# Transposing half of the last unit's probabilities with VectorE and moves, and a new order of the last programs of a graph attention kernel

### Which function is being tuned?

```python
def attention(x, mask, Wq, bq, Wk, bk, Wv, bv, Wo, bo):
    scale = 1.0 / math.sqrt(32)                      # 16 heads of 32
    q, k, v = heads(x @ Wq + bq), heads(x @ Wk + bk), heads(x @ Wv + bv)
    scores = jnp.einsum('bhqd,bhkd->bhqk', q, k) * scale
    scores = jnp.where(mask[:, None] == 0, -jnp.inf, scores)
    out = jnp.einsum('bhqk,bhkd->bhqd', jax.nn.softmax(scores, axis=-1), v)
    return out.transpose(0, 2, 1, 3).reshape(b, s, 512) @ Wo + bo

result = layernorm(x + attention(x, adj, Wq, bq, ...))   # x (128, 128, 512) float32, adj (128, 128, 128) int32
```

### Which lines change?

The first two batches of the last unit, and all of unit 14, take the way of the earlier units: GpSimd, VectorE's blocks, DMA. Only batches 2 and 3 of the last unit are still transposed on TensorE. GpSimd takes over the low parts of the last rows. The stores of the last batches are issued from the sync queue alone. The programs of all engines behind unit 13 are put in a new order.

```diff
             return [(g, c) for g in range(2, NG) for c in range(KC)
                     if u == (KC - 1 + min(c, 2) if g == 2 else KC * (g - 1) - 2 + c)]
-        def t_count(u, i):
-            return GB * (u - FIRST_T) + i + 1
+        def by_blocks(u, i):
+
+            return u < LAST or i < GB // 2
+
+        def t_count(i):
+            return i - GB // 2 + 1
...
             def store(b):
-                sp.wait_ge(normed, b + 1 if b < FINAL else FINAL + (b - FINAL) // 2 + 1)
+                if b < FINAL:
+                    sp.wait_ge(normed, b + 1)
+                else:
+                    sp.wait_ge(normed if b % 2 else final_normed, (FINAL if b % 2 else 0) + (b - FINAL) // 2 + 1)
                 sp.dma_start(out[b], row_cells(b)).then_inc(rows_stored[row_slot(b)], 16)
...
-            store(FINAL - 1)
-            for b in range(FINAL + 1, NB, 2):
+            move_blocks(LAST, 0)
+            for b in range(FINAL - GB, FINAL):
+                store(b)
+            for b in (FINAL, FINAL + 1, FINAL + 3, FINAL + 2):
                 store(b)
...
+            def rows_low(b):
+                pool.wait_ge(rows_hi_ready, b - FINAL + 1)
+                hi, lo = row_parts(b)
+                nc.gpsimd.tensor_tensor(lo, row_cells(b), hi.bitcast(F32),
+                                        ALU.subtract).then_inc(rows_lo_ready, 1)
...
+            for b in range(FINAL - 1, NB):
+                add_bo(b)
+            normalise(LAST, 0)
+            normalise(LAST, 1)
+            rows_low(FINAL)
+            rows_low(FINAL + 1)
             inverse_deviation(FINAL - 2)
+            rows_low(FINAL + 2)
+            rows_low(FINAL + 3)
             inverse_deviation(FINAL - 1)
             final_scales(FINAL)
             final_scales(FINAL + 2)
...
+                cut = TOK if u < LAST else TOK // 2
+                last = nc.scalar.activation(
+                    k_all[:, u % 2, :cut].rearrange("p (i b r) -> p i b r", b=P // BLK, r=BLK),
+                    kq_bank[:, :cut].rearrange("p (i r b) -> p i b r", b=P // BLK, r=BLK),
+                    ACT.Identity, bias=bias(K, c))
+                if cut < TOK:
+                    last = nc.scalar.activation(k_all[:, u % 2, cut:], kq_bank[:, cut:],
+                                                ACT.Identity, bias=bias(K, c))
+                last.then_inc(k_ready, 1)
...
-            for b in range(FINAL, NB):
-                rows_high(b)
             oT_high(LAST - 2)
             exps(LAST, 0)
-            probsT_out(LAST - 1, 0)
-            probsT_out(LAST - 1, 1)
             exps(LAST, 1)
-            probsT_out(LAST - 1, 2)
-            probsT_out(LAST - 1, 3)
+            rows_high(FINAL)
+            rows_high(FINAL + 1)
+            exps(LAST, 2)
             oT_high(LAST - 1)
-            exps(LAST, 2)
             exps(LAST, 3)
-            for i in range(GB):
-                probsT_out(LAST, i)
+            rows_high(FINAL + 2)
+            rows_high(FINAL + 3)
+            probsT_out(LAST, 2)
+            probsT_out(LAST, 3)
             oT_high(LAST, 0)
             oT_high(LAST, 1)
             for b in range(FINAL, NB, 2):
                 final_result(b)
-                act.wait_ge(final_normed, (b - FINAL) // 2 + 1)
-                act.dma_start(out[b], row_cells(b)).then_inc(rows_stored[row_slot(b)], 16)
...
+                inverse_sums(u, 0)
                 masked_scores(u, 3)
                 maxima(u, 3)
                 residual_of(u, A)
                 statistics_of(u, A)
                 if u <= KC + 1:
                     oT_low(u - 2)
-                if u < FIRST_T:
-                    inverse_sums(u, 1)
-                    turn(u, 0)
+                inverse_sums(u, 1)
+                turn(u, 0)
+                if u < LAST - 1:
                     result_of(u - 1, B)
-                    inverse_sums(u, 2)
-                    turn(u, 1)
-                    residual_of(u, B)
-                    inverse_sums(u, 3)
+                inverse_sums(u, 2)
+                turn(u, 1)
+                residual_of(u, B)
+                inverse_sums(u, 3)
+                if u < LAST - 1:
                     result_of(u, A)
-                    turn(u, 2)
-            normalise(LAST - 1, 0)
-            normalise(LAST - 1, 1)
-            result_of(LAST - 2, B)
-            residual_of(LAST - 1, B)
-            normalise(LAST - 1, 2)
-            normalise(LAST - 1, 3)
-            result_of(LAST - 1, A)
+                turn(u, 2)
             oT_low(LAST - 2)
             masked_scores(LAST, 0)
             maxima(LAST, 0)
             masked_scores(LAST, 1)
+            turn(LAST - 1, 3)
+            masked_scores(LAST, 2)
+            masked_scores(LAST, 3)
             maxima(LAST, 1)
+            maxima(LAST, 2)
+            maxima(LAST, 3)
+            inverse_sums(LAST, 0)
+            residual(FINAL - 1)
+            inverse_sums(LAST, 1)
             statistics_of(LAST - 1, B)
-            residual(FINAL - 1)
-            masked_scores(LAST, 2)
-            maxima(LAST, 2)
-            masked_scores(LAST, 3)
-            maxima(LAST, 3)
+            turn(LAST, 0)
+            turn(LAST, 1)
+            normalise(LAST, 2)
+            oT_low(LAST - 1)
+            normalise(LAST, 3)
             moments_of(FINAL - 1)
             mean_and_variance(FINAL - 1)
-            result_of(LAST - 1, B)
-            normalise(LAST, 0)
-            oT_low(LAST - 1)
-            for b in range(FINAL, NB):
-                rows_low(b)
-            normalise(LAST, 1)
-            result(FINAL - 1)
-            normalise(LAST, 2)
-            normalise(LAST, 3)
+            for b in range(FINAL - GB, FINAL):
+                result(b)
             oT_low(LAST, 0)
             oT_low(LAST, 1)
             for b in range(FINAL, NB):
...
             def probs_transposed(u, i):
-                pe.wait_ge(late_ready, t_count(u, i))
-                if u == FIRST_T and i < 2:
-                    pe.wait_ge(*filled_before(LAST, i))
-                else:
-                    pe.wait_ge(pT_ready, t_count(u, i) - 2)
+                pe.wait_ge(late_ready, t_count(i))
+                pe.wait_ge(*filled_before(LAST, i % 2))
                 for j in range(HC):
                     last = nc.tensor.transpose(pT_bank[i % 2][:, j * S:(j + 1) * S],
...
-                    if u < FIRST_T:
+                    if by_blocks(u, i):
                         pe.wait_ge(moved[i // 2], 64 * (u + 1))
                     else:
-                        pe.wait_ge(pT_ready, t_count(u, i))
+                        pe.wait_ge(pT_ready, t_count(i))
                     for j in range(HC):
                         h = HC * c + j
-                        right = (probsT_blocks()[:, i // 2, :, i % 2, j, :] if u < FIRST_T
+                        right = (probsT_blocks()[:, i // 2, :, i % 2, j, :] if by_blocks(u, i)
                                  else probsT[:, HC * i + j, :])
...
             output_projection(FINAL - 1)
-            probs_transposed(LAST - 1, 0)
-            probs_transposed(LAST - 1, 1)
             pe.wait_ge(o_lo_ready, LAST - 1)
             output_projection(FINAL, None, (0, 1))
-            probs_transposed(LAST - 1, 2)
-            probs_transposed(LAST - 1, 3)
+            pe.wait_ge(masked, GB * NU)
+            output_projection(FINAL + 1, None, (0, 1))
+            output_projection(FINAL + 2, None, (0, 1))
             attention_out(LAST - 1)
-            pe.wait_ge(masked, GB * NU)
-            for b in range(FINAL + 1, NB):
-                output_projection(b, None, (0, 1))
-            for b in range(FINAL, NB):
-                output_projection(b, None, (2,))
-            probs_transposed(LAST, 0)
-            probs_transposed(LAST, 1)
+            output_projection(FINAL + 3, None, (0, 1))
+            output_projection(FINAL, None, (2,))
+            output_projection(FINAL + 1, None, (2,))
+            probs_transposed(LAST, 2)
+            output_projection(FINAL + 2, None, (2,))
+            probs_transposed(LAST, 3)
+            output_projection(FINAL + 3, None, (2,))
             add_rows(FINAL)
-            probs_transposed(LAST, 2)
-            probs_transposed(LAST, 3)
             attention_out(LAST, 0)
-            attention_out(LAST, 1)
             for b in range(FINAL + 1, NB):
                 add_rows(b)
+            attention_out(LAST, 1)
             for b in range(FINAL, NB):
                 output_projection(b, None, (3,))
```

More of the change, by code:

```diff
@@ L53, in gnn_attention @@
     LAST = NU - 1
-    FIRST_T = LAST - 1
     BLK = 32
@@ L320, in _ @@
                     load_rows(u + 1)
-                if o_batch(u - 1, A) is not None:
+                if u < LAST - 1 and o_batch(u - 1, A) is not None:
                     store(o_batch(u - 1, A))
-                if u <= FIRST_T:
-                    move_blocks(u - 1, 0)
+                move_blocks(u - 1, 0)
                 for g, c in splits_x(u - 1):
```

(66 more changed lines are left out.)

### What did one profiled run look like?

One profiled execution on the slowest core, in us unless ns is written; L12 is line 12 of the kernel. 1 busy time (PEld: TensorE's weight loads), 2 busy tenths in 40 slices (PEclk: granted clock), 3 DMA queues, 4 the chain that ended last, 5 costly groups with the idle time before them and its releaser, 6 DMA issues.

```text
span 237.0 us, 5415 instructions; the slowest of 8 cores (236.2 to 237.1 us)
## 1 busy us (share of the span) xinstructions
PE 224.8 (95%) x1860; PEld 181.0 (76%) x1860; DVE 188.3 (79%) x356; ACT 165.0 (70%) x624; POOL 123.1 (52%) x143
## 2 busy tenths in 40 slices
PE   7699999999999999999999999999999999999970
PEld 7578787778887878787887878787878878776750
DVE  2448899958797969997987769997977769899572
ACT  4567999886977967658493948567493938877412
POOL 1050634774747678756467466836267469412021
PEclk9999999999999999999999999999999999999997
DMA  6999452199756664486655535262459416111104
GB/s 145 294 292 336 134 122 59 35 210 290 187 127 157 161 163 141 138 210 174 162 136 143 118 83 124 99 142 86 93 140 243 105 33 147 44 48 44 44 3 178
DMA packets 27964, 33.14 MB, mean 140 GB/s; under 512 B 3232, under 2 KB 19616, under 8 KB 27936
## 3 DMA queue, kind: packets, MB, share of 16 engines
q1 hardware_dynamic: 27648, 32.26, 51.6%
q10 hardware_dynamic: 288, 0.52, 0.6%
HBM read 13.90 MB, written 4.19 MB: 76 GB/s over the span
## 4 chain that ended last, share of the span: by engine, by line
PE 87%; DVE 3%; DMA 3%; ACT 3%; issue 1%; ACTq 1%; SPq 1%; POOL 1%; POOLq 0%
PE pT_bank L858 35%; PE kq_bank L858 33%; PE scores L921 7%; PE oy_bank L954 6%; DMA probsT<-xT 3%; PE scores L858 3%; PE oy_bank L858 2%; ACT probs L516 1%; ACT probsT L524 1%; PE pT_bank L932 1%; ACTq L620 1%; PE scores L994 1%; ACT rows L543 1%; DVE moments L712 1%; DVE probs L682 1%
## 5 line engine op out<-in xcount | busy, mean ns | idle before, releaser
L516 ACT ACTIVATE probs<-probs,neg_max 128x128 f32<-128x128 f32 x256 | 99.1, 393 | 7.7 <-DVE neg_max L655 7.7
L380 POOL TENSOR_TENSOR probs<-probs,inv_sum 128x512 f32<-128x512 f32 x56 | 59.4, 1065 | 73.8 <-DVE inv_sum L667 73.7
L516 ACT ACTIVATION_READ_ACCUMULATOR probs<-probs,neg_max 128x1 f32 x256 | 49.3, 193 | 0.0
L655 DVE TENSOR_REDUCE neg_max<-probs 128x4 f32<-128x512 f32 x64 | 43.9, 686 | 2.2
L647 DVE TENSOR_TENSOR probs<-scores,mask_add 128x512 f32<-128x512 f32 x64 | 43.1, 673 | 1.5 <-PE scores L921 1.5
L674 DVE STREAM_TRANSPOSE turned_probs<-probs 128x512 f32<-128x512 f32 x56 | 38.8, 693 | 2.7 <-POOL probs L380 1.9
L490 ACT ACTIVATE k_all<-kq_bank,bias_cols 128x512 f32<-128x512 f32 x16 | 11.0, 687 | 32.1 <-PE kq_bank L858 32.0
L858 PE MATMUL kq_bank<-xT_hi,wk_hi 128*128 128x512 f32 x64 | 26.6, 416 | 2.0 <-DVE xT_lo L632 1.9
L858 PE MATMUL pT_bank<-wv_hi,xT_hi 128*128 128x512 f32 x64 | 25.4, 397 | 0.0
L858 PE MATMUL kq_bank<-xT_lo,wk_hi 128*128 128x512 f32 x64 | 25.2, 394 | 0.0
L858 PE MATMUL pT_bank<-wv_lo,xT_hi 128*128 128x512 f32 x64 | 25.0, 391 | 0.0
(11 more groups left out here) (127 smaller groups left out, 437.3 us busy)
## 6 DMA issues: line engine op xcount, KB each, us to landing
probsT<-turned_probs SPq DMA_DIRECT2D x112, 128.0 KB, 2.7
rows<-x SPq DMA_DIRECT2D x16, 256.0 KB, 4.3
result<-rows SPq DMA_DIRECT2D x14, 256.0 KB, 2.2
x_raw<-xT SPq DMA_DIRECT2D x8, 256.0 KB, 3.4
probsT<-xT SPq DMA_DIRECT2D x4, 256.0 KB, 5.1
adj_in<-adj SPq DMA_DIRECT2D x16, 64.0 KB, 5.0
probs<-Wv SPq DMA_DIRECT2D x4, 256.0 KB, 8.0
rows<-xT SPq DMA_DIRECT2D x4, 256.0 KB, 8.3
```

The source lines that it names most:

```text
L380: nc.gpsimd.tensor_tensor(probs[two][:, heads(i), :], probs[two][:, heads(i), :], inv_sum[:, two, heads(i)].unsqueeze(2).broadcast_to([P, ...
L516: last = nc.scalar.activation(probs[two][:, h, :], probs[two][:, h, :], ACT.Exp, bias=neg_max[:, two, h:h + 1], accum_out=exp_sum[:, two, ...
L655: nc.vector.tensor_reduce(neg_max[:, two, heads(i)], probs[two][:, heads(i), :], axis=AX_X, op=ALU.max, negate=True).then_inc(max_ready, 1)
```

### What were the times without the change?

| | |
|---|---|
| time, median of 3 runs | 239.77 us (239.57 to 240.36) |
| profiled execution: its own time, its span | 238.87 us, 237.1 us |
| spans of the 8 cores | 236.2 to 237.1 us |
| TensorE busy | 224.8 us, 95% |
| VectorE, ScalarE, GpSimd busy | 79%, 70%, 52% |
| TensorE idle, 212 to 218 us | 0.76 us |
| TensorE idle, 224 to 230 us | 0.53 us |
| granted TensorE clock, 200 to 230 us | 1.00 |

### What was expected?

TensorE was taken to bound the stretch from the last unit's scores to its last matmul. 239.8 us less 1.7 for TensorE ending earlier and 0.8 for the stores gave 237.3 us, between 235.8 and 239.0.

### Faster or slower?

Run time went down by 0.67%.

The changed kernel took 238.3 us at the median (237.91 to 238.71, 4 runs) against 239.84 us for the kernel before on the same chip: a ratio of 0.9933, 95% interval 0.9909 to 0.9958. It is faster by 1.5 us. Run once more beside the experiments it took 237.3 us against 239.42 us, a ratio of 0.9921 (0.9901 to 0.9942).

The account below looks back on a forecast made before the run.

Parts of the forecast that it names:

- 24 transposes, about 3.2 us of TensorE's work: Last unit's scores to last matmul: removing 24 of 32 transposes takes about 3.2 us off TensorE, not all coming back.
- It idles only about 1.3 us: Kernel before, last unit's scores to its last matmul: TensorE idles only about 1.3 us at full granted clock.
- 2.8 us of waiting: Changed tail: TensorE waits 2.8 us where 1.3 stood, 1.5 more, so it ends about 1.7 us earlier.
- the halves of the last unit: Last unit on TensorE: its halves add 0.2 us to the three predicted waits.
- I count 0.8 us: After the last matmul: stores on the sync queue start the second scaling 1.1 us earlier, four issues return part; 0.8 us gained.
- The strongest way to slower: GpSimd's longer program delays VectorE's low part of the last output and TensorE, 3.5 us more, giving 240.8 us; slower 0.07.

### Why the forecast of a faster kernel held, and where its terms missed

The forecast was 237.3 us, 2.5 us under the kernel before, with a range of 235.8 to 239.0. Measured were 238.3 us against 239.84 us, and 237.3 us against 239.42 us when run again, so it came out 1.5 and 2.1 us faster and not 2.5. That the second time equals the forecast to the tenth is luck, as the kernel before was 0.4 us faster there too and errors of both signs met in the sum. The direction and the range held; four terms of the sum were mis-sized, and one loss was not in it.

The main cause of the measured outcome is work taken off TensorE, which is the limit from the last unit's scores to the last matmul. That stretch fell from 23.86 to 21.54 us on the median core. With 24 transposes put back into the changed kernel, and nothing else altered, it grew to 23.25 us and the kernel took 238.47 us instead of 237.3. So 1.7 of the 2.3 us are the transposes. The other 0.6 us belong to the rest of the tail's change, its new order and fewer copies: with as many transposes as before TensorE had no wait left, where it had idled 0.76 us, 0.71 of it until ScalarE had copied transposed probabilities. Neither the order nor the copies were tried apart.

**"24 transposes, about 3.2 us of TensorE's work": the size was off.** The forecast added the rows' durations, 1.03 to 1.11 us for each eight. The next matmul starts 0.79 us after the first of the eight; with a slower restart behind them that is 0.88 us, 2.6 us for 24. The Trainium skill, "TensorE: Matmul & The Clock Gate", section "Step-by-step: what each phase is for", says that the drain of one matmul overlaps the filling of the next, so that a stream costs less than the single latencies. The trace agrees: one transpose's row lasts 272 ns, and eight of them start within 0.79 us, 99 ns each.

**"It idles only about 1.3 us" before: the size was off.** From the last scores to the last matmul it was 0.76 us. The other 0.53 us came from a window that ended at 230 us, behind the last matmul, whose row ends at 229.47 us; that was no wait.

**"2.8 us of waiting" after: this step failed most.** The forecast followed the programs and named three waits: 0.6 us until the masked scores are out of their banks, 0.7 for the last move of unit 14, and 1.3 for VectorE's low part of unit 14's output; 0.2 more went to the halves of the last unit. Only the last wait came, 0.83 us instead of 1.3. On core 2 of the changed kernel, whose last scores start at 207.07 us, VectorE was done with masking at 212.39 us and TensorE used the first of these banks at 212.44 without idling; it came to the attention of unit 14 at 215.41 us and did not idle there either, though that was close, as the transfers of that unit's moves went on until between 215.2 and 215.4 us. Nor did it idle at the halves of the last unit, but to split them cost work: from start to start they held it 0.57 and 0.58 us, where unit 14 in one piece held it 1.01. The two errors pull against each other: about 0.6 us too much work taken off, about 1.4 us too much waiting added. The forecast gave the stretch 1.7 us, it got 2.3.

**"I count 0.8 us" for the stores: mechanism right, size off.** With the last four stores moved to the sync queue and nothing else changed in the kernel before, ScalarE's second scaling came 0.97 us sooner after the last matmul (forecast 1.1), but the end behind it grew from 3.52 to 3.96 us, so that 0.5 us was left; the kernel took 238.81 us against 239.42, a ratio of 0.9979 (0.9962 to 0.9996). The four stores had moved in two bursts with a gap; now they are one unbroken burst of 2.8 us at nearly 380 GB/s, and it ends some 0.6 us sooner. The Trainium skill, "DMA: Bandwidth & Descriptors", section "Issuing engines are not separate DMA queues", says that transfers share the same 16 DMA engines whichever engine starts them, and that issuing from several saves only the time to start them. The trace agrees: one queue moved the four stores as fast as two. Here issuing from two cost time, as the second issuer was also the engine that scales.

**Not in the sum: the start.** The change also put ScalarE's second copy of k ahead of the third high part of Wv. VectorE's masking in unit 0 then begins 0.44 us later, and TensorE idles 0.99 us instead of 0.48 in front of the scores of unit 2. With that line alone put back, the stretch from the second copy of q to the third copy of k fell from 11.10 to 10.58 us on the median core. The time was 237.15 us, which by itself is no clear difference from 237.3. The forecast looked only at the tail.

**The strongest way to slower did not open.** It was that GpSimd's longer program would hold VectorE before the low part of the last output, and TensorE with it. GpSimd's longer program, busy 5.84 of 6 us from 218 to 224 us, let VectorE make the low part of the last output without holding TensorE.

Together: -2.3 in TensorE's stretch, -1.0 up to the scaling, +0.4 in the last transfers, +0.44 in the start give about -2.5 us. The median span of the run again fell by 2.55 us. In the first trace it fell by only 1.6 us, because the first copies came 0.5 us later than in the trace of before and the stretch from the third copy of k to the last scores took 0.3 us more; the 0.3 us did not come back, and the first copies moved from trace to trace in both kernels. The time fell by less than the spans, 2.1 us where the span of the slowest core fell by 2.85: what the time has beyond that span was 1.75 to 1.84 us in 15 runs of the kernel before and 1.96 to 3.13 in eight runs of the changed one. The traces do not reach there, and the cause stays open.

### What carries over to other kernels?

Price work taken off a bound engine by the distance between starts, not by the sum of row durations, and close the window of an idle count at the engine's last instruction. An issuing engine that also computes on the last chain should not issue stores; but once its delay is gone, the transfer itself is the next limit and takes part of the gain. When a diff says that it touches the tail, look at its lines in the start too: a swap of two instructions there cost 0.5 us, about a fifth of what the tail gained. A gain read from the spans need not reach the time in full: compare both.

### What did the runs show that was not expected?

- In the kernel before, ScalarE's first store issue lasted 1.65 to 1.80 us over the eight cores and its second 0.34 us, while the sync queue's store issues lasted 0.33 to 0.44 us. It began 0.13 us after an issue on the sync queue. The gap between the two scalings, 2.6 to 2.7 us on all eight cores, fits with it. Why it is so long stays open.
- A switch from 128x128 transposes back to 128x512 matmuls costs TensorE 0.09 us in the first step behind it (0.32 us instead of 0.23).
- The first copy of k, 12 us into the kernel, moved between 11.39 and 13.65 us over cores and runs at an unchanged program. This is as large as the effects in question, so differences between two kernels are better read from one event to the next on all eight cores than from the ends of the spans.
- What the time of a run has beyond the span of its slowest core was 1.75 to 1.84 us in the 15 runs of the kernel before and 1.76 to 1.83 in the ten with only the stores moved, but 1.96 to 3.13 in the eight of the changed kernel, 1.93 to 3.21 in the four with the start line put back and 1.89 to 2.04 in the six with the transposes put back. So it goes with the change and not with the stores; what does it stays open.
